# Routing stage of a gated expert kernel: low weight halves by TensorE and ScalarE, logits with x stationary, one-hots with the pairs innermost

## The chip, the cores and the metric

One Trainium2 chip, one core. The metric is the device time of one execution in microseconds (us); lower is better. The engines are PE (TensorE; PEld is its weight load), ACT (ScalarE), DVE (VectorE), POOL (GpSimd) and SP (SyncE, which here only issues DMAs). "Granted clock" is the share of its full clock that PE was given in a stretch: 1.00 is 2.4 GHz and 0.50 is 1.2 GHz.

## The reference, cut to what matters

```python
x = x + tanh(g_xattn[0]) * L0_xattn(layernorm(x), ctx)
x = x + tanh(g_ffn[0])   * L0_ffn(layernorm(x))        # mixture of experts, the stage of this case
x = x + tanh(g_xattn[1]) * L1_xattn(layernorm(x), ctx)
x = x + tanh(g_ffn[1])   * L1_ffn(layernorm(x))

def L0_ffn(x):                       # 4096 tokens of 256, 8 experts, hidden 1024
    probs = softmax(x @ Wg + bg)     # 8 logits a token
    top 2 experts a token, their weights normalised to sum 1
    y_e = gelu(x @ W1[e] + b1[e]) @ W2[e] + b2[e]
    return sum over the two experts of weight * y_e
```

## The kernel before, in words

The kernel runs four blocks one after another; all engines meet at the border of each. Block 1 is the first attention (to 263 us), block 2 the routing stage `gating()` (263 to 370 us, lines 897 to 1158), block 3 the experts (`experts()`, to about 800 us), block 4 the second attention and the low-rank layer. Every weight and activation of the experts is used as a sum of two fp16 numbers, a high part and a low part (the fp32 value less the high part), with the weights scaled by 64 (`WS`). The split of W1 lies inside block 1. The split of W2 lies in the routing stage: W2 is 16 pieces of 128 x 1024 fp32. For each, `w2_hi` (lines 867 to 874) has ACT write the fp16 high part and then scale the raw fp32 piece in place, and `w2_lo` (876 to 879) has POOL subtract the one from the other.

The routing stage itself has two halves. In the first, tokens come in 8 groups of 4 tiles of 128 (`GT` = 4, `NG` = 8). For a group DVE computes means and variances (1054, 1057), POOL the reciprocal roots (940, 942), DVE the normalised rows (1066); ACT writes their fp16 high part (970) and POOL the low part in one instruction of 128 x 1024 (947); SP stores both to the table `xs` in HBM (909). PE transposes the rows in fp32 (996), ACT copies them out (974), and PE multiplies with `wg`, the 8 columns of Wg, as the stationary operand and 256 token columns moving (1010). That gives 8 x 512 logits, which ACT copies (965) and PE turns back to one row per token (1019). `pairs` runs these steps as a loop of two groups a turn on PE and ACT.

The second half starts when all logits are there (semaphore `s_lg`). DVE runs one chain of dependent instructions (each `link` makes DVE wait for its own last result): bias, top two experts (1091 to 1104); PE counts with two matmuls (1031, 1032); DVE turns counts into slot positions (1109 to 1126). Then for each of 8 groups DVE writes one-hot rows of the position's high and low digits for 8 (choice, tile) pairs: `oh_hi` by an equality over 8 x 82 elements (1132), `oh_lo` over 8 x 128 (1135), and `oh_hi` times the token number (1139). Its pairs are outermost, and the two operands compared are each broadcast along one of the dimensions. PE multiplies the pairs up (8 matmuls of 128 x 82 a group, 1038), which yields `slot_token`, the table that the experts gather by. A small tail (1145 to 1158) computes the expert of each tile, the table and the two gate weights.

Loads of W2: SP issues expert 0 early, experts 1 to 3 and the last in between the `xs` writes of the first four groups, and experts 4 to 6 after `s_lg`, since they go where the groups' buffers lay. In the code of before, ACT's first W2 piece comes after all group work; POOL's 16 subtractions come after its group work. The order on each engine is written out by hand and is the program's order.

Of the kernel before, what the change touches and what calls it, by code (L numbers as in the profile page):

```python
# [12 lines left out]
P = 128  # L13
# [9 lines left out]
def flamingo_kernel(nc, a, out):  # L23
# [36 lines left out]
    with ctx:  # L60
# [37 lines left out]
        ident16 = sb("ident16", [P, P], F16)  # L98
        b_row = sb("b_row", [P, D])
# [638 lines left out]
        raw_last2 = view(work, 0, [2, Q2])  # L738
        GT = 4
# [6 lines left out]
        logits_T = wkv1_early[0:E, 0].rearrange("p a b n -> p a (b n)")  # L746
# [20 lines left out]
        iota_lo = view(work, c_o, [P], F16)  # L767
        iota_hi = view(work, c_o + 64, [NH], F16)
        token = view(work, c_o + 64 + NH // 2, [T], F16)

        h_o = c_o + 64 + NH // 2 + T // 2
        oh_lo = view(work, h_o, [2, 2, GT, P], F16)
        oh_hi = view(work, h_o + 2 * GT * P, [2, 2, GT, NH], F16)
# [3 lines left out]
        lohi = view(work, p_o + 6 * T, [2, 2, T], F16)  # L777
# [12 lines left out]
        s_w2 = [sem("w2_first_loaded"), sem("w2_rest_loaded")]  # L790
# [3 lines left out]
        s_wlo = sem("w2_lo")  # L794
        s_gl = sem("gate_inputs_loaded")
# [11 lines left out]
        s_lt = sem("gate_logits_by_expert")  # L807
        s_lc = sem("gate_logits_copied")
# [57 lines left out]

        def w2_hi(act, q):
# [18 lines left out]
        pSlot = banks[:, 6, 0:NH]  # L886
# [10 lines left out]
        def gating():  # L897
            with nc.Block() as block:
                @block.sync
                def _(sp):  # L900
# [4 lines left out]
                    w2_loads(sp, range(1), False, s_w2[0])  # L905
                    for g in range(NG):
                        sp.wait_ge(s_xl, g + 1)
                        sp.wait_ge(s_xh, g + 1)
                        sp.dma_start(xs_t[:, GT * g:GT * (g + 1), :], xs_g[:, g % 2].rearrange("p t s d -> p t (s d)")).then_inc(s_st[g % 2], 16)
                        if g < 4:  # L910
                            w2_loads(sp, range(g + 1, min(g + 2, 4)), g == 3, s_w2[0])
# [3 lines left out]
                    w2_loads(sp, range(4, E - 1), False, s_w2[1])  # L915

                @block.gpsimd
                def _(pool):
                    nc.gpsimd.iota(iota_e, pattern=[[1, E]], base=-E, channel_multiplier=0,
# [6 lines left out]
                    nc.gpsimd.iota(iota_lo, pattern=[[1, P]], base=0, channel_multiplier=0,  # L926
                                   allow_small_or_imprecise_dtypes=True).then_inc(s_gc, 1)
                    nc.gpsimd.iota(iota_hi, pattern=[[1, NH]], base=0, channel_multiplier=0,
                                   allow_small_or_imprecise_dtypes=True).then_inc(s_gc, 1)
                    nc.gpsimd.iota(token, pattern=[[P, T]], base=-T * P // 2, channel_multiplier=1,  # L930
# [5 lines left out]
                    def reciprocal_roots(k, g0, g1):  # L936
                        cols = slice(GT * g0, GT * g1)
                        n = GT * (g1 - g0)
                        pool.wait_ge(s_ag, GT * g1)
                        nc.gpsimd.tensor_tensor(rs_all[:, 1, cols], mv_all[:, cols, 1], eps.to_broadcast([P, n]), ALU.add).then_inc(s_rs, 1)  # L940
                        pool.wait_ge(s_rs, 2 * k + 1)
                        nc.gpsimd.tensor_tensor(rs_all[:, 0, cols], rs_all[:, 1, cols], minus_half.to_broadcast([P, n]), ALU.pow).then_inc(s_rs, 1)
# [6 lines left out]
                    reciprocal_roots(0, 0, 1)  # L949
                    for g in range(NG):  # L950
                        if g + 1 < NG:
                            reciprocal_roots(g + 1, g + 1, g + 2)
                        x_lo(g)
                    for q in range(N2):
                        w2_lo(pool, q)

                @block.scalar
                def _(act):
                    act.wait_ge(s_b1t, 1)
                    nc.scalar.copy(b1_cols[:].rearrange("p e f -> p (e f)"), pB1).then_inc(s_b1, 1)  # L960

                    def logits_copy(g, par):

                        act.wait_ge(s_lt, g + 1)
                        nc.scalar.copy(logits_T[:, par], banks[0:E, 3 + par, :]).then_inc(s_lc, 1)

                    def step(g, par, h):
# [3 lines left out]
                        for pair in range(2):  # L971
                            act.wait_ge(s_tx, 2 * g + (pair + 1))
                            wait(act, s_lt, g - 1)
                            nc.scalar.copy(xT_g[:, par, pair], pGX[:, pair]).then_inc(s_tc, 1)
                        if not isinstance(g, int) or g > 0:
                            logits_copy(g - 1, 1 - par)
                    pairs(act, NG, step)
                    logits_copy(NG - 1, 1)
                    for q in range(N2):
                        w2_hi(act, q)  # L980
                        if q == N2 // 2:
                            act.wait_ge(s_se, 1)
                            nc.scalar.activation(top_v[:, 3, :], top_v[:, 3, :], ACT.Exp).then_inc(s_ex, 1)

                @block.tensor
                def _(pe):
# [3 lines left out]
                    def step(g, par, h):  # L990
# [10 lines left out]
                        if not isinstance(g, int):  # L1001
                            back(g - 2, par)
# [11 lines left out]
                    def back(g, par):  # L1014

                        pe.wait_ge(s_lc, g + 1)
                        for j in range(GT):

                            last = nc.tensor.matmul(banks[:, 2, bass.ds(g * (GT * E) + j * E, E)],
                                                    logits_T[:, par, j * P:(j + 1) * P], ident[0:E, 0:E],  # L1020
                                                    start=True, stop=True)
# [10 lines left out]
                    nc.tensor.matmul(banks[:, 4, 0:NCOL], ones16, sel, start=True, stop=True).then_inc(s_pf, 1)  # L1032

                    def hot(g, par, first=False, last_one=False):
                        pe.wait_ge(s_hot, 2 * g + 2)
                        for k in range(2):
                            for j in range(GT):
                                last = nc.tensor.matmul(pSlot, oh_lo[:, par, k, j, :], oh_hi[:, par, k, j, :],
# [910 lines left out]
```

## Time and profile before

| what | before |
|---|---|
| median of 3 runs (range) | 1287.52 us (1286.69 to 1287.94) |
| the profiled execution | 1288.54 us, of it the span of the trace 1286.8 us |
| busy share PE / DVE / ACT / POOL | 88% / 73% / 52% / 45% |
| mean granted clock of PE | 0.944 |

All times inside the trace are counted from the start of its span. The profiled execution is one more execution beside the three; it took 1.0 us more than their median, and the span is 1.7 us shorter than its own time.

### The profile page before, as it was taken

To read this page: it belongs to the slowest core of one execution; us is meant where nothing else is said; L and a number is where in the kernel's file an instruction comes from. 1 tells how busy PE (TensorE), PEld (TensorE's weight loads), DVE (VectorE), ACT (ScalarE), POOL (GpSimd) and SP (SyncE) were. 2 spreads that over 40 slices of the span, in tenths; PEclk is the share of its full clock that TensorE was granted. 3 is DMA by queue.
4 is the path that set the end of the run, shared out by engine and by line. 5 is a ranking of instruction groups with operands and counts; after the bars stand their busy time and mean duration, and the time that the engine had idled before them with its cause. 6 is when DMAs were issued, how large, how long until landed. Compare 5 with 4: busy or idle time off the path is not lost. (4 is left out here: it accounts for less than half of the span.)

```text
span 1286.8 us, 29530 instructions
## 1 busy us (share of the span) xinstructions
PE 1136.8 (88%) x8932; PEld 910.2 (71%) x8933; DVE 937.3 (73%) x1836; ACT 668.2 (52%) x1799; POOL 577.0 (45%) x664
## 2 busy tenths in 40 slices
PE   6699999975049999999999999896899999977897
PEld 4478888843039989888988888694677777754443
DVE  4799999887965555555555555265899999976997
ACT  2499999837513323233323333253566666645775
POOL 4677777557611111111111111125899999730100
PEclk9799999978559999999999999998899999989999
DMA  5250000065012211111111112303111111000001
GB/s 169 83 172 10 1 1 1 1 204 189 0 50 87 57 45 49 49 49 49 49 49 45 48 45 48 103 20 67 34 34 34 33 34 34 17 1 1 34 33 66
DMA packets 51178, 67.33 MB, mean 52 GB/s; under 512 B 6708, under 2 KB 41648, under 8 KB 50993
## 3 DMA queue, kind: packets, MB, share of 16 engines
q1 hardware_dynamic: 44209, 47.69, 11.5%
q0 software_dynamic: 6912, 18.88, 5.4%
q8 instruction: 35, 0.57, 0.2%
q14 instruction: 22, 0.18, 0.0%
HBM read 47.95 MB, written 18.61 MB: 52 GB/s over the span
## 5 line engine op out<-in xcount | busy, mean ns | idle before, releaser
L1299 ACT ACTIVATE work<-banks,b_cols 128x256 f32<-128x256 f32 x312 | 131.0, 471 | 300.1 <-PE banks L1237 300.1
L572 ACT ACTIVATE work<-banks,nmax 128x77 f32<-128x77 f32 x1024 | 228.9, 388 | 0.2
L1237 PE MATMUL banks<-work,region_a 128*128 128x256 f16 x1872 | 225.7, 274 | 0.9 <-DVE work L1310 0.9
L691 PE MATMUL banks<-region_b,work 128*128 128x256 f16 x1920 | 222.3, 274 | 3.3 <-DVE x_res L511 3.3
L1252 PE MATMUL banks<-region_b,work 128*128 x1872 | 223.3, 273 | 0.0
L691 PEld LDWEIGHTS banks<-region_b,work 128*128 128x128 f16 x1920 | 188.8, 98 | 26.2 <-DVE work L499 2.9
L1237 PEld LDWEIGHTS banks<-work,region_a 128*128 x1872 | 183.9, 98 | 23.9 <-issue 1.2
L1252 PEld LDWEIGHTS banks<-region_b,work 128*128 128x128 f16 x1872 | 181.5, 98 | 20.3
L1317 DVE CAST work<-work 128x512 f16<-128x512 f32 x156 | 66.2, 424 | 151.7 <-ACT work L1299 151.5
L625 POOL TENSOR_TENSOR work<-work,srec 128x1232 f32<-128x1232 f32 x64 | 143.9, 2248 | 42.5 <-DVE srec L545 42.5
L1203 POOL COPY idx_ring<-slot_token 128x2 int32 (+1 forms) x41 | 7.5, 183 | 334.0 <-PE banks L1226 307.4
L580 ACT ACTIVATE work<-banks 128x1280 f16<-128x1280 f32 x64 | 79.3, 1239 | 107.9 <-PE banks L673 106.3
L656 PE MATMUL banks<-region_a,work 128*128 128x462 f16 (+1 forms) x576 | 114.6, 345 | 11.4 <-DVE work L551 7.3
L476 DVE TENSOR_REDUCE smax<-banks 128x6 f32<-128x462 f32 (+1 forms) x192 | 107.9, 574 | 21.1 <-PE banks L656 19.0
L1319 DVE TENSOR_TENSOR work<-work 128x512 f16<-128x512 f32 x156 | 108.0, 692 | 5.4
L499 DVE SCALAR_TENSOR_TENSOR work<-banks,work 128x1280 f16<-128x1280 f32 x64 | 94.5, 1477 | 3.9 <-ACT work L580 3.9
L656 PEld LDWEIGHTS banks<-region_a,work 128*128 128x128 f16 x576 | 56.1, 100 | 53.2 <-DVE work L551 11.3
L528 DVE TENSOR_REDUCE ssum<-work 128x16 f32<-128x1232 f32 x64 | 91.5, 1429 | 1.6 <-ACT work L572 1.6
L1210 POOL DMA_INDIRECT work<-xs,idx_ring x80 | 78.2, 977 | 30.8 <-issue 30.8
L673 PE MATMUL banks<-ident,work 128*128 128x128 f32 x640 | 85.8, 283 | 6.8 <-DVE work L499 5.1
L673 PEld LDWEIGHTS banks<-ident,work 128*128 128x128 f32 x640 | 75.5, 147 | 18.3 <-POOL work L625 8.8
L656 PE MATMUL banks<-region_b,work 128*128 128x308 f16 (+2 forms) x384 | 65.4, 310 | 9.2 <-DVE work L551 4.9
(223 smaller groups left out, 1729.9 us busy)
## 6 DMA issues: line engine op xcount, KB each, us to landing
ys<-work SPq DMA_DIRECT2D x39, 256.0 KB, 2.1
region_a<-in_L_ffn_W SPq DMA_DIRECT2D x31, 256.0 KB, 2.9
region_b<-in_L_ffn_W SPq DMA_DIRECT2D x7, 1024.0 KB, 8.1
x_res<-in_x SPq DMA_DIRECT2D x4, 1024.0 KB, 11.0
xs<-region_b SPq DMA_DIRECT2D x8, 512.0 KB, 3.7
out<-x_res SPq DMA_DIRECT2D x8, 512.0 KB, 2.9
wkv_early<-in_L_xattn_w_kv SPq DMA_DIRECT2D x6, 256.0 KB, 3.4
work<-xs,idx_ring POOLq DMA_INDIRECT x80, 2.8
```

Source lines behind the costliest of these rows:

```text
L476: nc.vector.tensor_reduce(smax[:, par, h0:h0 + n], pS[:, b, 0:n * SK].rearrange("p (h k) -> p h k", h=n), AX, ALU.max).then_inc(max_done, 1)
L499: nc.vector.scalar_tensor_tensor(out=PT[:, par, 1].rearrange("p j n -> p (j n)"), in0=pT, scalar=PS, in1=PT[:, par, 0].rearrange("p j n -> ...
L528: nc.vector.tensor_reduce(ssum[:, par, :], S[:, par, 0:HK].rearrange("p (h k) -> p h k", k=SK), AX, ALU.add).then_inc(sum_done, 1)
L572: nc.scalar.activation(S[:, par, h * SK:(h + 1) * SK], pS[:, b, at:at + SK], ACT.Exp, bias=nmax[:, par, h:h + 1], scale=softmax_scale).the ...
L625: nc.gpsimd.tensor_tensor(z, z, srec[:, par, :].unsqueeze(2).to_broadcast([P, H, SK]), ALU.mult).then_inc(nrm_done, 1)
L656: last = nc.tensor.matmul(banks[:, 1 + bank, o0:o1], xT[:, par, px, cc, :], Gof(pg, batch, cc)[:, g0:g0 + o1 - o0], start=(n == 0), stop=( ...
L673: last = nc.tensor.transpose(pT[:, j * P:(j + 1) * P], S[:, odd, j * P:(j + 1) * P], ident[:])
L691: last = nc.tensor.matmul(pO, PT[:, par, pp, j, :], VW[:, pv, b2, j, :], start=(n == 0), stop=(n == 3 * J - 1))
L1237: last = nc.tensor.matmul(banks[:, b, (f % 2) * TT:(f % 2) * TT + TT], wA[:, bass.ds(e, 1), o:o + P].rearrange("p a m -> p (a m)"), xgT[:, ...
L1252: last = nc.tensor.matmul(pY[:, s, :], hh[:, b, ph, k, s * P:(s + 1) * P], wB[:, bass.ds(e, 1), o:o + D].rearrange("p a m -> p (a m)"), st ...
L1299: nc.scalar.activation(hf[:, b % 2, k * TT:(k + 1) * TT], banks[:, b, k * TT:(k + 1) * TT], ACT.Gelu, bias=b1f[:, bass.ds(e * FC + (2 * b ...
L1319: nc.vector.tensor_tensor(h_lo, hf[:, b % 2, :], h_hi, ALU.subtract).then_inc(s_lo, 1)
```

## The change: what it does

1. W2's low halves: POOL no longer takes part. PE forms the difference of a piece in PSUM, half a piece (512 columns) at a time: an fp32 matmul with the identity on the raw piece, and an fp16 matmul with minus identity over 64 (`minus_ident`, new, made by POOL) on the high part, added in the same bank. ACT copies it out with scale 64 as fp16 (two instructions of 128 x 512). ACT's in-place scaling is gone. Pieces 0 to 3 are done in the iterations of groups 4 to 7, 4 to 8 after the last logits, 9 to 12 after the two counting matmuls, 13 to 15 between the one-hot matmuls.
2. Logits: x transposed is the stationary operand and `wg` (8 columns) moves, so that the result has one row per token at once; the copy by ACT and the turning back by PE are gone.
3. POOL's low part of x is four instructions of 128 x 256 for one of 128 x 1024; the addition of eps moves from POOL to DVE.
4. One-hots: the 8 pairs are the innermost dimension of `oh_lo`, `oh_hi` and of their constants (`iota_lo`, `iota_hi`, now written out over the pairs by POOL). So every operand of the three DVE instructions has step 1 innermost, and the operands of the one-hot matmuls have step 8 elements (16 bytes).
5. SP loads experts 0 and 1 first, 2 after group 0, 3 and the last after group 1; experts 4 to 6 still come after `s_lg`. The four instructions of the gate weights move to the start of the experts' block. PE's and ACT's loops are written out.

```diff
         def w2_hi(act, q):
-            act.wait_ge(s_w2[0], 16 * 5)
-            if q >= 8:
-                act.wait_ge(s_w2[1], 16 * 3)
-
-            wait(act, s_wlo, q - 1)
+            w2_loaded(act, q)
             nc.scalar.activation(piece_b16[:, q, 0, :], w2_raw(q), ACT.Copy, scale=WS).then_inc(s_whi, 1)
-            nc.scalar.activation(w2_raw(q), w2_raw(q), ACT.Copy, scale=WS).then_inc(s_whi, 1)
-
-        def w2_lo(pool, q):
-            pool.wait_ge(s_whi, 2 * q + 2)
-            nc.gpsimd.tensor_tensor(piece_b16[:, q, 1, :], w2_raw(q), piece_b16[:, q, 0, :],
-                                    ALU.subtract).then_inc(s_wlo, 1)
+
+        def w2_difference(pe, q):
+
+            w2_loaded(pe, q)
+            for k in range(2):
+                cols = slice(k * BANK, (k + 1) * BANK)
+                wait(pe, s_wlo, 2 * (q - 1) + k + 1)
+                nc.tensor.matmul(banks[:, 6 + k, :], ident[:], w2_raw(q)[:, cols], start=True, stop=False)
+                pe.wait_ge(s_whi, q + 1)
+                nc.tensor.matmul(banks[:, 6 + k, :], minus_ident[:], piece_b16[:, q, 0, cols],
+                                 start=False, stop=True).then_inc(s_wd, 1)
+
+        def w2_lo(act, q):
+            for k in range(2):
+                act.wait_ge(s_wd, 2 * q + k + 1)
+                nc.scalar.activation(piece_b16[:, q, 1, k * BANK:(k + 1) * BANK], banks[:, 6 + k, :], ACT.Copy,
+                                     scale=WS).then_inc(s_wlo, 1)
...
                     def x_lo(g):
                         pool.wait_ge(s_xh, g + 1)
                         wait(pool, s_st[g % 2], 16 * (g // 2))
-                        nc.gpsimd.tensor_tensor(xs_g[:, g % 2, :, 1, :], xn_g[:, g % 2], xs_g[:, g % 2, :, 0, :],
-                                                ALU.subtract).then_inc(s_xl, 1)
...
+                        for j in range(GT):
+                            nc.gpsimd.tensor_tensor(xs_g[:, g % 2, j, 1, :], xn_g[:, g % 2, j], xs_g[:, g % 2, j, 0, :],
+                                                    ALU.subtract).then_inc(s_xl, 1)
...
+                    for g in range(NG):
+                        step(g, g % 2, g // 2)
+                        q = g - NG + W2_EARLY
+                        if q >= 0:
+                            w2_hi(act, q)
+                        if q >= 1:
+                            w2_lo(act, q - 1)
+                    for q in range(W2_EARLY, N2):
                         w2_hi(act, q)
-                        if q == N2 // 2:
+                        w2_lo(act, q - 1)
+                        if q == W2_MORE + 1:
...
-                            for c in range(C):
-                                last = nc.tensor.matmul(banks[0:E, 3 + par, pair * 2 * P:(pair + 1) * 2 * P], wg[:, c, :],
-                                                        xT_g[:, par, pair, c, :], start=(c == 0), stop=(c == C - 1))
-                        last.then_inc(s_lt, 1)
...
+                            for j in range(2):
+                                at = bass.ds(g * (GT * E) + (2 * pair + j) * E, E)
+                                for c in range(C):
+                                    last = nc.tensor.matmul(banks[:, 2, at], xT_g[:, par, pair, c, j * P:(j + 1) * P],
+                                                            wg[:, c, :], start=(c == 0), stop=(c == C - 1))
                         last.then_inc(s_lg, 1)
-                    pairs(pe, NG, step)
+                    pe.wait_ge(s_mi, 1)
+                    for g in range(NG):
+                        step(g, g % 2, g // 2)
+                        if g > NG - W2_EARLY:
+                            w2_difference(pe, g - NG + W2_EARLY - 1)
                     product(NG - 1, 1)
-                    back(NG - 2, 0)
-                    back(NG - 1, 1)
+                    for q in range(W2_EARLY - 1, W2_MORE):
+                        w2_difference(pe, q)
 
                     pe.wait_ge(s_se, 2)
                     pe.wait_ge(s_gc, 4)
                     sel = sel16.rearrange("p t e -> p (t e)")
                     nc.tensor.matmul(banks[:, 3, 0:NCOL], tri, sel, start=True, stop=True).then_inc(s_pf, 1)
                     nc.tensor.matmul(banks[:, 4, 0:NCOL], ones16, sel, start=True, stop=True).then_inc(s_pf, 1)
...
+                    for q in range(W2_MORE, W2_LATE):
+                        w2_difference(pe, q)
...
+                                last = nc.tensor.matmul(pSlot, oh_lo[:, par, :, k * GT + j], oh_hi[:, par, :, k * GT + j],
+                                                        start=g == 0 and k == 0 and j == 0,
+                                                        stop=g == NG - 1 and k == 1 and j == GT - 1)
                         last.then_inc(s_hm, 1)
...
+                    for g in range(NG):
+                        hot(g, g % 2)
+                        if W2_LATE + g < N2:
+                            w2_difference(pe, W2_LATE + g)
...
+                        def here(v, n):
+
+                            return v[:, bass.ds(g, 1)].rearrange("p a k j -> p a (k j)").to_broadcast([P, n, PER_G])
                         wait(dve, s_hm, g - 1)
...
-                        nc.vector.tensor_tensor(oh_lo[:, par], iota_lo.unsqueeze(1).unsqueeze(1).to_broadcast([P, 2, GT, P]),
-                                                lohi[:, 0, :, four].unsqueeze(3).to_broadcast([P, 2, GT, P]),
+                        nc.vector.tensor_tensor(oh_lo[:, par], iota_lo, here(lohi[:, 0], P),
                                                 ALU.is_equal).then_inc(s_hot, 1)
```

`W2_EARLY, W2_MORE, W2_LATE` are 5, 9 and 13. `w2_loaded` makes PE and ACT wait for the load of the piece: pieces 0 to 3, pieces 4 to 7 with 14 and 15, and pieces 8 to 13, each on a semaphore of its own.

## Rows read from the trace of the kernel before

**Rows 1.** Busy time by stretch: window, length, PE, PEld, DVE, ACT, POOL, granted clock, DMA share, GB/s.

```profile
278.00:283.00 5.00, 4.14 (x29) 2.67 (x27) 4.96 (x14) 3.50 (x7) 3.38 (x3) 1.00 0.96 322
283.00:288.00 5.00, 5.00 (x22) 2.38 (x21) 4.93 (x17) 2.41 (x5) 3.38 (x3) 0.66 1.02 321
...
308.00:327.00 19.00, 0.26 (x2) 0.13 (x2) 18.27 (x14) 16.76 (x19) 18.69 (x9) 0.57 0.53 166
...
346.00:369.00 23.00, 5.83 (x64) 4.33 (x64) 22.80 (x32) 0.00 (x0) 0.00 (x0) 0.50 0.00 0
```

**Rows 2.** The longest wait of PE in the routing stage: total us, times, longest us.

```profile
PE banks L1038 <- DVE work L1139: 34.5, 8, 21.1
```

**Rows 3.** Timeline of DVE, the chain: start, duration, line, shapes [idle before <-releaser].

```profile
307.63 0.42 DVE L1091 TENSOR_TENSOR work<-banks,work 128x256 f32<-128x256 f32 x1 [7.77 <-PE banks L1019]
...
308.54 2.17 DVE L1096 TENSOR_TENSOR work<-work 128x256 f32<-128x256 f32 x1
...
326.27 0.41 DVE L1104 TENSOR_TENSOR work<-work 128x256 f16<-128x256 f32 x1
327.38 2.00 DVE L1109 TENSOR_TENSOR_SCAN work<-work,banks 128x32 f32<-128x32 f32 x8 [0.70 <-PE banks L1032]
...
330.81 0.17 DVE L1111 TENSOR_SCALAR work<-work 128x8 int32<-128x8 int32 x1
331.02 2.00 DVE L1112 CAST work<-work 128x8 f32<-128x8 int32 x1
```

**Rows 4.** Timeline of POOL: the W2 subtractions, one x subtraction, one constant.

```profile
264.24 0.24 POOL L926 IOTA work<- 128x128 f16 x1
...
279.07 2.12 POOL L947 TENSOR_TENSOR region_b<-region_b 128x1024 f16<-128x1024 f32 x1 [1.77 <-ACT region_b L970]
...
308.31 31.09 POOL L878 TENSOR_TENSOR region_b<-region_b 128x1024 f16<-128x1024 f32 x14 [5.17 <-ACT region_b L874]
```

**Rows 5.** Timeline of DVE: normalised rows of groups 0 and 3, statistics, one-hots, tail.

```profile
266.94 1.35 DVE L1066 TENSOR_SCALAR region_b<-x_res,work 128x256 f32<-128x256 f32 x4
...
277.01 1.39 DVE L1054 BATCH_NORM_STATS2 work<-x_res 128x6 f32<-128x256 f32 x4
...
278.73 3.26 DVE L1066 TENSOR_SCALAR region_b<-x_res,work 128x256 f32<-128x256 f32 x4
...
345.65 0.84 DVE L1132 TENSOR_TENSOR work<-work 128x656 f16<-128x656 f16 x1
346.41 1.22 DVE L1135 TENSOR_TENSOR work<-work 128x1024 f16<-128x1024 f16 x1
...
366.77 0.47 DVE L1145 TENSOR_TENSOR work<-work 1x312 f32<-1x312 f32 x1
...
369.46 0.19 DVE L1158 TENSOR_TENSOR topw<-topw,work 128x32 f32<-128x32 f32 x1
376.57 0.69 DVE L1310 COPY work<-banks 128x1024 f16<-128x1024 f16 x1 [6.92 <-PE banks L1226]
```

**Rows 6.** Timeline of PE: transposes, logits, turning back, one-hot matmuls.

```profile
268.35 1.97 PE L996 MATMUL banks<-ident,region_b 128*128 128x128 f32 x8 [1.24 <-DVE region_b L1066]
...
287.59 1.09 PE L996 MATMUL banks<-ident,region_b 128*128 128x128 f32 x8
288.62 1.89 PE L1010 MATMUL banks<-region_b,work 128*8 128x256 f32 x8
...
305.64 1.95 PE L1019 MATMUL banks<-ident,wkv_early 8*128 8x8 f32 x16
...
348.44 0.73 PE L1038 MATMUL banks<-work 128*128 128x82 f16 x8 [21.09 <-DVE work L1139]
```

**Rows 7.** Timeline of ACT: copies from PSUM, a W2 piece, the next block's first instruction.

```profile
297.06 1.06 ACT L974 COPY region_b<-banks 128x512 f32<-128x512 f32 x2
...
306.23 1.05 ACT L873 ACTIVATE region_b<-region_b 128x1024 f16<-128x1024 f32 x1
...
370.15 1.28 ACT L136 ACT_TABLE_LOAD   x1 [28.64 <-PEq L898]
```

More of the change, by code:

```diff
@@ L98, in flamingo_kernel @@
         ident16 = sb("ident16", [P, P], F16)
+        minus_ident = sb("minus_ident", [P, P], F16)
         b_row = sb("b_row", [P, D])
@@ L766, in flamingo_kernel @@
         c_o = i_o + NCOL + 6 * T
[L767 to L773, printed above, removed]
+        PER_G = 2 * GT
+        iota_lo = wkv1_early[:, 0, 0].rearrange("p s n -> p (s n)").bitcast(F16).rearrange("p (n q) -> p n q", q=PER_G)
+        iota_hi = wkv1_early[:, 0, 1].rearrange("p s n -> p (s n)").bitcast(F16)[:, 0:NH * PER_G].rearrange("p (n q) -> p n q", q=PER_G)
+        token = view(work, c_o, [NG, 2, GT], F16)
+        h_o = c_o + T
+        oh_lo = view(work, h_o, [2, P, PER_G], F16)
+        oh_hi = view(work, h_o + 2 * GT * P, [2, NH, PER_G], F16)
         p_o = h_o + 2 * GT * (P + NH)
@@ L776, in flamingo_kernel @@
         lohi_i = view(work, p_o + 2 * T, [2, 2 * T], I32)
-        lohi = view(work, p_o + 6 * T, [2, 2, T], F16)
+        lohi = view(work, p_o + 6 * T, [2, NG, 2, GT], F16)
         t_o = p_o + 8 * T
@@ L885, in flamingo_kernel @@
         pB1 = banks[:, 5, 0:E * FC]
-        pSlot = banks[:, 6, 0:NH]
+        pSlot = banks[:, 0, 0:NH]
         xs_t = xs.rearrange("(t p) d -> p t d", p=P)
@@ L914, in _ @@
                     sp.wait_ge(s_lg, NG)
-                    w2_loads(sp, range(4, E - 1), False, s_w2[1])
+                    w2_loads(sp, range(4, E - 1), False, s_w2[2])
                 @block.gpsimd
                 def _(pool):
+                    nc.gpsimd.tensor_scalar(minus_ident[:], ident16[:], -1.0 / WS, None, ALU.mult).then_inc(s_mi, 1)
                     nc.gpsimd.iota(iota_e, pattern=[[1, E]], base=-E, channel_multiplier=0,
@@ L946, in x_lo @@
                         wait(pool, s_st[g % 2], 16 * (g // 2))
[L947 to L949 removed]
+                        for j in range(GT):
+                            nc.gpsimd.tensor_tensor(xs_g[:, g % 2, j, 1, :], xn_g[:, g % 2, j], xs_g[:, g % 2, j, 0, :],
+                                                    ALU.subtract).then_inc(s_xl, 1)
+                    reciprocal_roots(0)
                     for g in range(NG):
                         if g + 1 < NG:
[L952 removed]
+                            reciprocal_roots(g + 1)
                         x_lo(g)
[L954 to L955 removed]
                 @block.scalar
@@ L972, in step @@
                             act.wait_ge(s_tx, 2 * g + (pair + 1))
-                            wait(act, s_lt, g - 1)
+                            wait(act, s_lg, g - 1)
                             nc.scalar.copy(xT_g[:, par, pair], pGX[:, pair]).then_inc(s_tc, 1)
[L975 to L979, printed above, removed]
+                    for g in range(NG):
[6 more added lines that the diff above has]
+                    for q in range(W2_EARLY, N2):
                         w2_hi(act, q)
-                        if q == N2 // 2:
+                        w2_lo(act, q - 1)
+                        if q == W2_MORE + 1:
                             act.wait_ge(s_se, 1)
                             nc.scalar.activation(top_v[:, 3, :], top_v[:, 3, :], ACT.Exp).then_inc(s_ex, 1)
+                    w2_lo(act, N2 - 1)
                 @block.tensor
@@ L1032, in _, with hot @@
                     nc.tensor.matmul(banks[:, 4, 0:NCOL], ones16, sel, start=True, stop=True).then_inc(s_pf, 1)
-                    def hot(g, par, first=False, last_one=False):
+                    for q in range(W2_MORE, W2_LATE):
+                        w2_difference(pe, q)
+                    def hot(g, par):
                         pe.wait_ge(s_hot, 2 * g + 2)
@@ L1037, in hot @@
                             for j in range(GT):
-                                last = nc.tensor.matmul(pSlot, oh_lo[:, par, k, j, :], oh_hi[:, par, k, j, :],
-                                                        start=first and k == 0 and j == 0,
-                                                        stop=last_one and k == 1 and j == GT - 1)
+                                last = nc.tensor.matmul(pSlot, oh_lo[:, par, :, k * GT + j], oh_hi[:, par, :, k * GT + j],
+                                                        start=g == 0 and k == 0 and j == 0,
+                                                        stop=g == NG - 1 and k == 1 and j == GT - 1)
                         last.then_inc(s_hm, 1)
-                    hot(0, 0, first=True)
-                    hot(1, 1)
-                    with pe.Fori(1, NG // 2 - 1) as i:
-                        for par in range(2):
-                            hot(2 * i + par, par)
-                    hot(NG - 2, 0)
-                    hot(NG - 1, 1, last_one=True)
+                    for g in range(NG):
+                        hot(g, g % 2)
+                        if W2_LATE + g < N2:
+                            w2_difference(pe, W2_LATE + g)
                 @block.vector
@@ L1337, in tile @@
                         hidden(i, 3)
+                    dve.wait_ge(s_ex, 1)
+                    nc.vector.tensor_scalar(top_v[:, 4, :], top_v[:, 3, :], 1.0, None, ALU.add).then_inc(s_gw, 1)
+                    dve.wait_ge(s_gw, 1)
+                    nc.vector.reciprocal(top_v[:, 5, :], top_v[:, 4, :]).then_inc(s_gw, 1)
+                    dve.wait_ge(s_gw, 2)
+                    nc.vector.tensor_scalar(topw[:, 0, :], top_v[:, 5, :], gscale[:, 1:2], None, ALU.mult).then_inc(s_gw, 1)
+                    dve.wait_ge(s_gw, 3)
+                    nc.vector.tensor_tensor(topw[:, 1, :], topw[:, 0, :], top_v[:, 3, :], ALU.mult).then_inc(s_gw, 1)
                     dve.wait_ge(s_b2, 16)
```

73 lines of the change are left out of this document (31 added, 42 removed).

## The prediction

> **What bounds the kernel now.** I read the busy time by stretch first, for the whole routing stage (263 to 370 us, one twelfth of the span), then the timeline of each engine in it. The stage has two limits. Up to 308 us several engines are full at once: DVE 4.96 of 5 us in one stretch, PE 5.00 of 5 in the next [rows 1]. After the last logits PE has 0.26 us of work in 19 us, and DVE is full to the end of the stage; PE waits 34.5 us for it [rows 1, 2]. So from 307.63 on, the path is DVE's chain, and ACT and POOL, which split W2 beside it, end at about 342 us with some 28 us to spare. The next block begins at 370.15, right behind DVE's last instruction [rows 5, 7].
>
> DVE's chain is itself mostly waiting. An elementwise instruction over 128 x 256 with both inputs in SBUF shows 2.17 us, and one over 128 x 8 shows 2.00, while the same kinds take 0.41 to 0.42 and 0.17 when they are let through [rows 3]. POOL in that time runs subtractions of 31.09 / 14 = 2.2 us each, back to back [rows 4]. The slow ones of DVE last as long as one of POOL's, so I read that each waits out one subtraction. Taking POOL off W2 takes that away, and that is the gain; the rest of the sum is what PE's order puts in its place.
>
> **The sum.** I follow the new order from the start of the stage and compare the end of DVE's work with 369.65 us, where it ends now [rows 5].
>
> Start. POOL must write its constants over the pairs: 1024 and 656 elements for 128 and 82. One of 128 takes 0.24 us [rows 4]; in proportion they would cost 1.7 and 1.1 us more, with a fixed share in the 0.24 less. I take 1.2 for both and 0.3 for `minus_ident`; less the addition that leaves POOL and the time it waits for DVE now, the first root comes about 0.8 us later.
>
> Groups 0 to 3. DVE sets the pace. Statistics of a group take 1.72 us (277.01 to 278.73), normalised rows 1.35 when free and 3.26 beside POOL's one subtraction of 2.12 [rows 4, 5]; now 4.7 us a group. The added small addition is 0.2. With four subtractions of a quarter, DVE waits for the rest of one (0.55) if it then gets its four instructions through in a row, and for up to all that is left (1.6) if the two take turns: 3.8 to 4.9 us a group. That back-to-back DVE instructions go through is what the one at 326.27 shows: it ran in 0.41 right behind a blocked one, with POOL's next subtraction due [rows 3]. I take 4.0 to 4.2, so that PE begins group 4 at 286 for 287.59 now.
>
> Groups 4 to 7. Here PE takes over. A group is transposes 1.09 (1.0 without loop code), the logits, and a W2 piece. Logits with x stationary are 8 fp32 products of 8 columns, two passes each: the nearest row is the turning back, 16 such passes, set by the weight load, in 1.95 [rows 6]. It replaces 1.89 + 1.0. A W2 piece: two halves of one fp32 product over 512 columns and one fp16 of 512. Four fp32 products of 256 columns take 1.89, so one of 512 is 0.9 to 0.95; the fp16 half as many cycles a pass and one pass for two, 0.22. A piece is 2.3 us, at a bound of 4.5 at the lower clock, since the cold transposes take 1.97 for 1.09 [rows 6]. Group: 1.0 + 1.95 + 2.25 = 5.2; four of them and the last logits: 286 + 20.8 + 1.95 = 308.8. So the first half gains nothing: the last logits come at 308.5 to 309 for 307.6. What ACT has in a group (1.05 + 1.06 + 1.05 + 1.06 = 4.2 [rows 7]) fits under 5.2.
>
> First chain, and the counts. DVE now needs for twelve instructions over 128 x 256 12 x 0.45 (0.42 and a gap), one small one and the sum: 6.0 for 19.05 us; it is done at 314.8. But the two counting matmuls stand in PE's queue behind pieces 4 to 8. Beyond a piece's 2.3 on PE, ACT must do a high part and two copies (1.0 + 1.06), and their interleaving makes it 2.4: pieces 4 to 7 end at 318. Piece 8 is in the load that begins with the last logits; that load keeps the DMAs busy for 0.53 x 19 = 10.1 us [rows 1], to 318.7, ACT then makes its high part before it releases the banks of piece 7, and PE ends piece 8 at 322.7. Of the 13 us taken from the chain the counts get 4: 323.3 for 327.38. This is where most of the first gain goes.
>
> Second chain. 18.27 us now (327.38 to 345.65). Free: scans 2.04, six small at 0.20, seven over 128 x 256 at 0.45, one of them with a turned input 0.2 more, five casts and integer steps at 0.23: 7.7. The one-hots begin at 331.0 for 345.65. PE's pieces 9 to 12 (9.6 us) end at 332.9.
>
> One-hots. Now 0.75 + 1.13 + 0.75 = 2.64 us a group, one element a cycle. No row shows an fp16 equality with packed operands. The bounds are today's 2.64 and what an fp16 copy of 1024 elements shows: 0.69 for 1.22 [rows 5], which gives 0.41 + 0.60 + 0.41 = 1.43. I take 1.43, since every operand now has the copy's layout innermost. DVE may write group g + 2 only after the matmuls of g. PE: hot 0.73 [rows 6], piece 2.35, three times: hots 0 to 3 end at 333.7, 336.8, 339.9, 342.9; from there DVE is the limit: groups 5, 6, 7 end at 344.4, 345.8, 347.3. The matmuls' 16-byte steps are not in the trace: between 0.4 for eight (today's at the full clock) and 1.97 (eight cold fp32 ones), I take today's 0.73.
>
> Tail: 366.77 to 368.66 today, 1.9 us; the gate weights' 1.0 us lies in the next block where DVE waits 6.92 us anyway [rows 5]; uncovered it would cost that 1.0. DVE ends at 347.3 + 1.9 = 349.2, and the next block starts 0.5 later, at 349.7 for 370.15: **20.5 us less**. PE and ACT are done before. The other blocks have the same instructions; I cost them at 0 (bounds -1 and +2, the experts' first steps at the lower clock as now).
>
> The profiled execution would be 1288.5 - 20.5 = 1268.0; it ran 1.0 above the median, so the median is forecast at **1267 us**.
>
> **A rule against the change.** The page SBUF — State Buffer of the Trainium skill, in the section on the DMA port swizzle, says that SBUF is read in lines of 16 bytes and that accesses need two hits a line for full bandwidth. The one-hot matmuls would have one hit a line. Whoever follows it expects rival A below; the trace has no fp16 operand with such a step and so shows neither.
>
> **Rivals.**
> A. The stepped operands make the one-hot matmuls the limit. At 1.97 a group: hot and piece 4.3 three times, then 1.97 five times, 333.0 + 12.9 + 9.9 = 355.8; the table is ready 7 us later, 1274. For it: each matmul loads 128 stationary columns in steps. Against it: PE has slack in the last groups. Chance 17%.
> B. The one-hots stay at one element a cycle (runs of 8 too short, or the broadcast in the middle): 331.0 + 8 x 2.64 = 352.1, 5 us later, 1272. Chance 8%.
> C. POOL's quarters and DVE take turns, 4.9 us a group: PE starts group 4 at 288.5, 2.5 us later, all of it carried through: 1269.5, inside the forecast's own range.
> D. The other side: PE at 1.2 GHz. The clock fell to 0.66 in one full stretch and was 1.00 in the one before; it is 0.50 in the one-hots [rows 1]. Then a group with a piece is 2.0 + 3.9 + 4.5 = 10.4 us, the last logits come at 331.5, pieces 4 to 8 end at 354, 9 to 12 at 373, and the stage ends near 396: 26 us more, 1313. It decides from about half of PE's work in these 60 us at the low clock. Against it: PE's gaps almost vanish, and it had 1.00 in a stretch in which it was busy 4.14 of 5 us. Slower than before at 3%; half of it, 1275 to 1284, another 5%.
> E. The change does not do what it says: DVE waited for something else than POOL. Then the counts come 4.1 and the second chain 10.6 us later than forecast: 1282. The equal lengths speak against it; 2%.
>
> **How the numbers follow.** The forecast with its own range 1261 to 1271 (last logits 3 us early or late, 1.3 us from hots at the full clock, 0.2 us a piece) has 65%. A, B and the milder D stretch it upwards. Range for 8 in 10: 1260 to 1278. What this kernel's measurements can tell from no change is about 0.2%, 2.6 us. Faster: all but D in full and a part of what is unnamed, 0.95; same 0.02; slower 0.03.
>
> **What would show it.** Right: no DVE instruction over 128 x 256 in the chain above 0.5 us; last logits within 3 us of 308; counts at 321 to 325 with PE, not DVE, late; one-hot instructions of 0.5 and 0.7; stage end 347 to 353. Wrong: hots above 1.4 us a group (A), one-hot equality of 1.2 (B), granted clock under 0.8 between 290 and 340 (D), chain instructions still at 2 us (E). The forecast falls as a whole if the stage ends after 357 or before 343.

## The result and the profile after

The changed kernel takes 1280.85 us (median of 5; 1280.01 to 1282.32) against 1287.94 for the kernel before (5 runs). The ratio is 0.9946, 95% interval 0.9932 to 0.9961: 7.1 us faster. The forecast was 1267, range 1260 to 1278. The sign was right and the size was not: 20.5 us were expected. The measured time lies where the forecast had the milder half of rival D (1275 to 1284, 5%).

The profiled execution has a span of 1278.3 us for 1286.8. The stage, from DVE's first instruction to ACT's table load in the next block, takes 99.7 us (262.19 to 361.84) for 106.7 (263.50 to 370.15). The span is 8.5 us shorter: 7.0 in the stage, 1.3 ahead of it, in a block with the same instructions, and 0.2 behind it. The stage begins anywhere from 261.9 to 264.9 us in the profiles shown here. All comparisons below are therefore by times from the stage's start.

Busy time by stretch in the changed kernel (window, length, PE, PEld, DVE, ACT, POOL, granted clock, DMA share, GB/s), the answer to [rows 1]:

```profile
278.00:283.00 5.00, 5.00 (x26) 5.00 (x26) 4.92 (x16) 2.23 (x4) 4.38 (x6) 0.50 1.06 353
283.00:288.00 5.00, 5.00 (x25) 5.00 (x26) 4.93 (x15) 3.16 (x4) 3.73 (x6) 0.50 1.05 354
...
293.00:298.00 5.00, 5.00 (x11) 2.55 (x12) 1.38 (x4) 1.38 (x2) 2.45 (x4) 0.50 0.31 105
298.00:303.00 5.00, 5.00 (x31) 3.83 (x30) 0.00 (x0) 3.85 (x6) 2.65 (x5) 0.92 0.02 3
...
323.00:328.00 5.00, 0.95 (x3) 0.10 (x1) 0.00 (x0) 0.90 (x1) 0.00 (x0) 0.82 0.72 228
328.00:333.00 5.00, 4.21 (x6) 1.63 (x7) 0.00 (x0) 2.67 (x5) 0.00 (x0) 0.50 0.00 0
```

PE is full from 278 on and has half its clock to about 298; the clock rises about when the first W2 piece (294.09 to 298.5) has run. It falls again in the hole at 323 to 328.

Timeline of DVE in the changed kernel, for [rows 3] and [rows 5]:

```profile
314.99 0.42 DVE L1100 TENSOR_TENSOR work<-banks,work 128x256 f32<-128x256 f32 x1 [9.60 <-PE banks L1023]
...
315.91 0.42 DVE L1105 TENSOR_TENSOR work<-work 128x256 f32<-128x256 f32 x1
...
320.59 0.42 DVE L1113 TENSOR_TENSOR work<-work 128x256 f16<-128x256 f32 x1
333.51 2.00 DVE L1118 TENSOR_TENSOR_SCAN work<-work,banks 128x32 f32<-128x32 f32 x8 [12.50 <-PE banks L1039]
...
335.96 0.17 DVE L1121 CAST work<-work 128x8 f32<-128x8 int32 x1
...
341.31 0.50 DVE L1146 TENSOR_TENSOR work<-wkv_early,work 128x656 f16<-128x656 f16 x1
341.73 0.68 DVE L1148 TENSOR_TENSOR work<-wkv_early,work 128x1024 f16<-128x1024 f16 x1
...
347.80 0.50 DVE L1146 TENSOR_TENSOR work<-wkv_early,work 128x656 f16<-128x656 f16 x1 [1.85 <-PE banks L1047]
```

The chain runs as forecast: 0.42 for 2.17 us, 0.17 for 2.00. But it starts at 314.99, and then DVE stands 12.50 us until the counts come. Later it waits 1.85 us for PE in each of three groups.

Timeline of PE in the changed kernel, for [rows 6]:

```profile
280.79 3.42 PE L1023 MATMUL banks<-work,region_b 128*128 128x8 f32 x16
...
299.55 1.85 PE L1023 MATMUL banks<-work,region_b 128*128 128x8 f32 x16
...
328.79 2.04 PE L886 MATMUL banks<-region_b,ident 128*128 128x512 f32 x2 [4.84 <-ACT region_b L894]
...
346.26 1.37 PE L1047 MATMUL banks<-work 128*128 128x82 f16 x8
347.46 1.04 PE L886 MATMUL banks<-work,ident 128*128 128x512 f32 x2
```

A group's logits take 3.42 us at the half clock and 1.85 at the full one. Piece 8 starts after 4.84 us without work. A set of eight one-hot matmuls takes 1.37 us (1.20 to the next start) at the full clock, where [rows 6] has 0.73 at the half, with operands that have no step.

Timeline of ACT and of POOL in the changed kernel, the wait for piece 8's load and the constants:

```profile
327.10 1.06 ACT L878 ACTIVATE region_b<-region_b 128x1024 f16<-128x1024 f32 x1 [4.67 <-DMA region_b<-in_L_ffn_W]
```

```profile
263.59 1.93 POOL L943 IOTA wkv_early<- 128x1024 f16 x1
265.48 1.28 POOL L945 IOTA wkv_early<- 128x656 f16 x1
```

### The profile page after: what moved, and what is told of

The parts are those of the page before. It is cut to its first block and busy times, and to the rows that moved or that the text cites. A ratio compares the mean times of both kernels' runs of the same rounds, so it can differ in the third digit from the quotient of the medians.

```text
span 1278.3 us, 29658 instructions
## 1 busy us (share of the span) xinstructions
PE 1175.0 (92%) x9028; PEld 937.9 (73%) x9029; DVE 899.9 (70%) x1845; ACT 665.7 (52%) x1807; POOL 546.0 (43%) x665
## 5 line engine op out<-in xcount | busy, mean ns | idle before, releaser
L657 PEld LDWEIGHTS banks<-region_a,work 128*128 128x128 f16 x576 | 56.1, 99 | 53.5 <-DVE work L552 11.6
```

Source lines behind the costliest of these rows:

```text
L657: last = nc.tensor.matmul(banks[:, 1 + bank, o0:o1], xT[:, par, px, cc, :], Gof(pg, batch, cc)[:, g0:g0 + o1 - o0], start=(n == 0), stop=( ...
```

## The experiments

All times in the table are us from the stage's start in one execution, the profiled one; "last logits" is the start of DVE's first instruction on them. The ratio is against the kernel before and rests on all executions. Executions of one kernel differ by 2 to 14 us, so small differences between rows can be those of the execution.

| kernel | last logits | scans (counts there) | one-hots | next block | ratio (95%) |
|---|---|---|---|---|---|
| before | 44.1 | 63.9 | 82.2 | 106.7 | 1 |
| changed | 52.8 | 71.3 | 79.1 | 99.7 | 0.9946 (0.9932 to 0.9961) |
| e1 old logits | 53.2 | 71.3 | 79.1 | 99.7 | 0.9951 (0.9933 to 0.9968) |
| e2 filler | 47.2 | 65.2 | 72.9 | 93.5 | 0.9903 (0.9878 to 0.9928) |
| e3 counts first | 52.9 | 62.1 | 69.9 | 97.6 | 0.9931 (0.9904 to 0.9957) |
| e4 one-hots only | 46.0 | 65.7 | 84.2 | 100.1 | 0.9962 (0.9945 to 0.9980) |
| e5 filler and counts | 53.3 | 62.5 | 70.3 | 98.0 | 0.9892 (0.9865 to 0.9919) |
| e6 two innermost | 46.9 | 56.1 | 63.9 | 85.0 | 0.9878 (0.9845 to 0.9911) |
| e7 logits only | 48.0 | 65.6 | 83.8 | 108.3 | 1.0010 (0.9989 to 1.0031) |
| e8 W2 only | 50.9 | 68.4 | 76.0 | 99.6 | 0.9963 (0.9951 to 0.9976) |
| e9 | 47.1 | 58.8 | 66.6 | 89.1 | 0.9875 (0.9852 to 0.9897) |
| e10 step only | 52.7 | 71.4 | 79.2 | 95.9 | 0.9920 (0.9896 to 0.9943) |
| e11 balanced | 45.0 | 54.2 | 62.0 | 83.2 | 0.9825 (0.9808 to 0.9841) |

My theory after the result: three delays in PE's queue ate the gain (the low clock in the groups, the counts behind a piece whose load is late, the stepped one-hot operands). The rivals are in each expectation.

**e7, logits only**, on the kernel before:

```diff
-  matmul(banks[0:E, 3 + par, ...], wg[:, c, :], xT_g[:, par, pair, c, :])   # 4 a group, then copy and back
+  matmul(banks[:, 2, at], xT_g[:, par, pair, c, j * P:(j + 1) * P], wg[:, c, :])   # 8 a group
```

> The kernel before with the logits alone changed (x transposed stationary, 8 columns of Wg moving; no copy by ACT, no turning back). Theory 1 (products with 8 moving columns leave PE's clock low): 0.50 through the groups, each group 1.95 + 3.42 = 5.4 us of PE for DVE's 4.7, the last logits 2 to 5 us later than now although PE has less to do, and the time 1289 to 1292. Theory 2 (the low clock in the changed kernel came from the longer start or the W2 pieces): the clock rises by 280 as before, the last logits come 3 us earlier, 1284.

Busy time by stretch, logits only:

```profile
278.00:283.00 5.00, 5.00 (x25) 5.00 (x26) 4.97 (x15) 2.82 (x4) 3.38 (x3) 0.50 1.04 352
288.00:293.00 5.00, 5.00 (x25) 5.00 (x26) 4.97 (x17) 2.22 (x3) 3.92 (x4) 0.50 1.04 330
298.00:303.00 5.00, 5.00 (x25) 5.00 (x26) 0.00 (x0) 2.12 (x3) 2.71 (x2) 0.50 0.31 105
```

PE is full and stays at 0.50, where before had 1.00 in each of these three stretches (0.66 between the first two, [rows 1]). The last logits come 3.8 us later with less work. The time is the same within the interval; the execution traced was one of the longer ones (1292.55 us, median 1289.14). The clock does not hang on that one execution: the mean over the whole program is 0.929 to 0.939 in all ten, and 0.942 to 0.951 in the 19 of the kernel before. The first theory holds in that the new logits leave the clock low with no W2 piece involved. Which property of the new products does it was not separated.

**e1, old logits** in the changed kernel (the reverse of that diff).

> The changed kernel with the old way to the logits (wg stationary, 256 token columns moving, copy by ACT, turning back by PE); all else as changed. Theory 1 (the clock): in the changed kernel PE's clock stays at 0.50 from 268 to 298 us although PE is busy 5.00 of 5 us, because the products with 8 moving columns leave it low; before, with 256 moving columns, it rose by 278. Then here the clock is near 1.00 from about 278 on, the pieces of groups 4 to 7 take 2.2 us each, and the last logits come at 308 to 311 us for 314.9; the stage ends 4 to 6 us earlier, 1275 to 1277. Theory 2 (no clock effect, the order of ACT and PE delays the groups): the clock rises at the same place and the last logits come at 315 or later, since PE has 0.3 us more work a group.

Busy time by stretch, old logits:

```profile
283.00:288.00 5.00, 5.00 (x31) 2.99 (x30) 4.60 (x15) 3.94 (x7) 4.53 (x7) 1.00 1.07 345
```

The clock half of the theory held (1.00 from 283 to 328; 0.67 in the stretch before). The time half did not. The old way asks more of PE: its logits and their way back took 1.89 + 1.05 us a group at the full clock, where the new ones take 1.85 there and 3.42 at the half. So the four groups with a W2 piece took 6.0 us each instead of 4.8, and the last logits stayed at 53. So with either way the last logits come some 8 us behind the forecast's 45.3. Part of that is neither clock nor work but the start (e8 below). The time, 1282.26 us, lies above the 1275 to 1277 expected.

**e2, filler**:

```diff
+ if g < 4:
+     for _ in range(4):
+         matmul(banks[:, 7, :], ident16[:], wA[:, 0, 0:BANK], start=True, stop=True)   # result unused
```

> The changed kernel with four fp16 matmuls of 512 columns added after each of groups 0 to 3 (they compute nothing that is used: high parts of W1 times the identity into a bank that is overwritten). Theory 1 (the clock is low because too little streams through PE): the added work of 1.7 us a group at the low clock pays for itself, the clock reaches 1.00 by about 280, the products of a group fall from 3.42 to 1.85 us and the last logits come at 308 to 312 for 314.9. Theory 2 (the low clock has nothing to do with what PE runs): the clock stays 0.50 to 298 and the last logits come 3 to 7 us later than 314.9.

Timeline of PE with the filler:

```profile
278.97 1.85 PE L1023 MATMUL banks<-work,region_b 128*128 128x8 f32 x16
...
288.50 1.85 PE L1023 MATMUL banks<-work,region_b 128*128 128x8 f32 x16
```

Work that nobody uses made the stage 6.2 us shorter: logits at 1.85 us, last ones at 47.2 for 52.8. That prices the clock in the changed kernel, less the time of the fillers themselves.

**e3, counts first**: `W2_MORE, W2_LATE = 8, 9` for 9, 13.

> The changed kernel with the two counting matmuls ahead of W2 piece 8, and pieces 9 to 15 between the one-hot matmuls (W2_MORE 8, W2_LATE 9 for 9 and 13). Theory 1 (the counts wait in PE's queue behind a piece whose load lands at 327): DVE's wait of 12.5 us ahead of its scans falls to about 1 us, its chain ends at 330, and then PE is the limit: eight pieces of 2.2 us and eight one-hot sets of 1.2 to 1.4 us after 328.8 end at 357 to 359 for 360.6; 1277 to 1279. Theory 2 (DVE's chain sets the end, as the forecast had it): the whole 12 us come off, the stage ends at 349 to 351 and the time is 1269 to 1271.

DVE's wait fell from 12.5 to 3.2 us and the one-hots began 9.2 us earlier, but the stage ended only 2.1 us earlier. From piece 8 to the end of the one-hots PE has no gap above 0.3 us, so the first theory holds in this: behind the load PE is the limit, not DVE. Its 1 us for the wait was too little. The wait that remained is the counts behind pieces 4 to 7.

**e4, one-hots only**, on the kernel before.

> The kernel before with the one-hots alone changed (8 pairs innermost, constants written out by POOL); POOL still subtracts W2. The three instructions take 0.50, 0.68 and 0.49 us for 0.83, 1.22 and 0.83, 1.43 a group for 2.64: 9.7 us off the stage, 1278. If the stepped operands of the matmuls cost what the changed kernel shows (eight in 1.2 to 1.4 us at the full clock, 0.73 before at the half), they cost more here at the half clock, up to 2.4 us a group: then PE is the limit and only 2 to 3 us come off, 1285.

One-hots to the next block: 15.9 us for 24.5, so the layout is worth 8.6 us. POOL's long constants took 2 us at the start and left 6.5. Timeline of PE, two sets in one line:

```profile
351.82 2.85 PE L1039 MATMUL banks<-work 128*128 128x82 f16 x16 [0.31 <-DVE work L1143]
```

A set took 1.43 us in pairs of groups at the half clock and set the pace at 1.57 a group, 0.14 above DVE. The price of up to 2.4 us that the expectation put on the half clock did not come true: a set with steps takes nearly the same at either clock (1.20 to the next start at the full one).

**e8, W2 only** (with the quartered subtraction and the new loads).

> The changed kernel with old logits and old one-hots, so W2's low parts by PE and ACT, with the quartered subtraction of x and the new loads, against before. The forecast's theory (DVE's chain waits for POOL's subtractions, and this goes): every instruction of the chain over 128 x 256 takes 0.42 to 0.43 us. From the runs so far: last logits at 53 us from the stage's start less 2 us of constants, counts behind piece 8, one-hots of 2.64 us a group: 51 + 18.2 + 7.8 + 21.1 + 1.9 + 0.8 = 101 to 103 us for 106.7, 1282 to 1284. Rival (the one-hots at the full clock hide behind PE's late pieces, so that old ones cost nothing): 98 us.

99.6 us, between the theory's 101 to 103 and the rival's 98, and the same as the whole change: the other two parts together gave nothing on top of it. The one-hots were 3.1 us slower than in the changed kernel (23.6 for 20.5, at DVE's 2.64 a group), but the last logits came at 50.9 for 52.8 and the scans at 68.4 for 71.3. Against e1, which differs in the one-hots and their constants alone, PE's first transposes start at 5.4 us for 7.6 and the last logits come 2.3 us earlier: the long constants delay the whole first half by that much. This run also shows a set without steps at the full clock, timeline of PE:

```profile
341.70 0.48 PE L1066 MATMUL banks<-work 128*128 128x82 f16 x8 [1.42 <-DVE work L1167]
342.02 1.09 PE L888 MATMUL banks<-region_b,ident 128*128 128x512 f32 x2
```

**e5, filler and counts**.

> Both earlier edits on the changed kernel: the four unused fp16 matmuls of 512 columns after each of groups 0 to 3, and the counts ahead of piece 8 with pieces 9 to 15 between the one-hots. Theory 1 (two separate delays: the low clock 6.1 us, the counts behind a waiting piece 2.1 us, each as measured alone): the stage from DVE's first instruction to the next block's table load takes 91.4 us for 99.7, the time is 1272 to 1273. Theory 2 (they are the same delay seen twice, since both end in PE waiting for the load): no better than the filler alone, 93.5.

In the profiled execution neither outcome: the filler did not hold the clock. Timeline of PE, e5:

```profile
279.07 1.85 PE L1023 MATMUL banks<-work,region_b 128*128 128x8 f32 x16
...
284.18 3.42 PE L1023 MATMUL banks<-work,region_b 128*128 128x8 f32 x16
```

The clock fell by 282.4, behind 0.6 us without work at 281.8, and the logits were as late as without the filler (53.3). That gap alone does not explain it: e2 had the same 0.63 us there, with its next transposes (1.09 us) and logits (1.87) still at the full clock, and e9 kept 1.00 over gaps of 1.05 and 0.84 us. What made the clock fall is not shown. Its four executions spread from 1270.2 us (mean granted clock 0.969) to 1277.2 (0.961), those of e6 from 1262.7 (0.969) to 1276.2 (0.958): the shorter time has the higher clock. The execution traced was the longest for e5 and the shortest for e6, so most of the 13 us between their rows is not the layout's; their medians are 5.7 us apart (1275.48 and 1269.75).

**e6, two innermost**, on e5:

```diff
- PER_G = 2 * GT;  oh_lo: [2, P, PER_G];      matmul(pSlot, oh_lo[:, par, :, k * GT + j], oh_hi[:, par, :, k * GT + j])
+ PER_G = 2;       oh_lo: [2, GT, P, 2];      matmul(pSlot, oh_lo[:, par, j, :, k], oh_hi[:, par, j, :, k])
```

> As the kernel with both edits, and the one-hots with two of the eight pairs innermost for all eight, so that PE reads them with a step of 2 elements (4 bytes) for 8 (16 bytes), and POOL writes 256 and 164 constant elements for 1024 and 656. Theory 1 (the 16-byte step is what makes eight one-hot matmuls take 1.2 us at the full clock, where 0.73 was seen at the half): they fall to 0.4 to 0.7 us, DVE's three instructions stay at 0.50, 0.68 and 0.49, the start of the groups comes 2 us earlier, and the stage takes 83 to 86 us for 91.4; 1265 to 1268. Theory 2 (any step is as slow, or the fp32 pieces beside them are the cause): 1.2 us as before and 1.5 to 2 us gained by the shorter constants alone, 89.5. Third outcome: runs of two are too short for DVE's double rate and its instructions take 0.83 and 1.22 again.

Timeline of PE with two innermost:

```profile
330.44 0.48 PE L1050 MATMUL banks<-work 128*128 128x82 f16 x8
330.76 1.09 PE L886 MATMUL banks<-region_b,ident 128*128 128x512 f32 x2
```

and of DVE:

```profile
328.15 0.68 DVE L1151 TENSOR_TENSOR work<-wkv_early,work 128x1024 f16<-128x1024 f16 x1
```

A set takes 0.32 us to the next start for 1.20, with DVE still at 0.68, and the same 0.32 as without any step (e8). So the step of 16 bytes was the cause, at 0.88 us a set; which of the two operands pays was not separated. The stage took 85.0 us in the shortest of four executions; the median time, 1269.75, lies above the 1265 to 1268 of the first theory. The page SBUF — State Buffer of the Trainium skill (section on the DMA port swizzle) asks for two accesses to each line of 16 bytes; a step of 4 bytes has four, one of 16 has one. By that rule the trace agrees: 0.32 us and 1.20. The same note lets 8 elements of bf16, which have the size of the fp16 ones here, be stepped over for free; that is the step of the changed kernel, and there the trace differs, so the measurement decides.

**e10, step only**, that layout alone on the changed kernel.

> The changed kernel with two of the pairs innermost for eight, nothing else. Theory (the step of 16 bytes costs 0.86 us a set on PE, and POOL's long constants 2 us at the start): sets of 0.34 us for 1.2, a set and a piece 2.5 for 3.36; the stage takes 4 x 0.9 us less at the one-hots and up to 2 less at the start, 94 to 97 us for 99.7; 1275 to 1278. Rival (DVE's 1.43 us a group is the limit there, PE's sets hide): 1 us or less.

Timeline of PE and of POOL:

```profile
346.90 0.48 PE L1047 MATMUL banks<-work 128*128 128x82 f16 x8
264.95 1.53 POOL L943 IOTA wkv_early<- 128x256 f16 x1
```

One-hots to the next block 16.6 us for 20.5, and the stage in 95.9 as expected. The last logits did not move (52.7): that half of the expectation fell. The shorter constants hardly took less time, 1.53 + 1.01 us for 1.93 + 1.28, so PE's first transposes came only 0.4 us earlier. The median time, 1279.81, lies above the 1275 to 1278 expected.

**e9** joined these with six fillers a group, `W2_EARLY` 4 and sixteen fillers behind the counts.

> The version that the runs point to: two of the pairs innermost; counts ahead of piece 8, pieces 9 to 15 between the one-hots; six unused fp16 matmuls of 512 columns after each of groups 0 to 4, and sixteen after the counts, while PE waits for piece 8; W2 pieces from group 5 on instead of group 4 (W2_EARLY 4), so that five pieces lie in the wait for the load. Theory (the end is last logits, plus 11.4 us of load, plus eight pieces and one-hot sets): last logits at 45 us from the stage's start for 47, piece 8 in 2.2 us for 3.6, the stage in 80 to 83 us for 85.0, and with the clock held through the groups less spread between runs: 1263 to 1266. Rival (the pieces in groups 4 to 7 are what holds the clock up): with one fewer the clock falls between groups, logits at 50 or later, 1270.

The clock held through the groups (1.00 from 278 on), and the stage took 89.1 us for 85.0 in e6. Timeline of ACT, e9:

```profile
291.80 1.04 ACT L979 CAST region_b<-region_b 128x1024 f16<-128x1024 f32 x1 [5.75 <-DMA xs<-region_b]
```

and of PE:

```profile
331.93 0.73 PE L1052 MATMUL banks<-work 128*128 128x82 f16 x8 [3.82 <-DVE work L1156]
332.46 2.06 PE L886 MATMUL banks<-region_b,ident 128*128 128x512 f32 x2
```

Neither theory: a store of `xs` stood behind 3 MB of W2 loads, and the first one-hot set now waited for DVE, with the clock gone for the piece behind it.

**e11, balanced**, mends these:

```diff
-                        if g < 2:
-                            w2_loads(sp, range(g + 2, g + 3), g == 1, s_w2[1])
+                        if g in (2, 4):
+                            w2_loads(sp, range(g // 2 + 1, g // 2 + 2), False, s_w2[1])
+                        if g == 6:
+                            w2_loads(sp, range(0), True, s_w2[1])
```

with `W2_EARLY, W2_MORE, W2_LATE = 4, 7, 11` and eight fillers between pieces 7 and 8.

> e9 with three places mended where its trace showed new waits: the loads of experts 2, 3 and the last go out after groups 2, 4 and 6 (ACT's high part of x in group 4 waited 5.75 us for a store of xs that stood behind 3 MB of loads); counts after piece 6; pieces 7 to 10 before the one-hots, eight unused matmuls between 7 and 8, the rest between the one-hots (W2_MORE 7, W2_LATE 11; hot 0 had waited 3.8 us for DVE and the clock had fallen). Theory (the stage is last logits, load, then PE's rest): last logits at 45 us from the start for 47.1, no wait of ACT for a store above 1 us, the stage in 80 to 83 us for 89.1 in e9 and 85.0 in e6; 1262 to 1266. Rival (DVE or PE sets the groups' pace, not the store): logits at 47 again, 84 to 86 us.

Last logits at 45.0, stage 83.2 us (0.2 above the range given), time 1265.32 us (1263.56 to 1267.95): 1.75% under the kernel before and the best of all. All its logits take 1.85 us. It still runs fillers whose result nobody uses; a real piece in their place was not tried.

## Why the prediction was wrong, step by step

The forecast had the stage in 86.2 us (263.5 to 349.7); it takes 99.7. The 13.4 us by its own steps:

- **Groups, last logits at 45.3: measured 52.8, +7.5 us. This is the step that failed most.** About 5.5 of it is the clock, the rest the start (below). It priced the logits at 1.95 us from a row at the full clock and transposes at 1.0. Both run at 0.50 until the first W2 piece: 3.42 and 1.74, so PE is the limit from group 1 on, not from group 4. Rival D named the low clock but got 8% in all, because "PE's gaps almost vanish"; its sign, a clock under 0.8 between 290 and 340, came true in part (0.50 from 293 to 298 and from 328 to 333). e7 shows PE without a gap at 0.50 from its second set of transposes to its last logits. With fillers in the first groups the last logits came at 47.2 (e2), and with their order mended at 45.0 (e11).
- **Logits to counts, 14.5 us: measured 18.5, +4.0.** That the counts stand behind piece 8 and its load was in the forecast. The load was mis-sized by 2.0 (11.4 from the first issue at 315.67 to ACT at 327.10, plus the issue 0.7 after the last logits; the forecast had 10.1 from the logits), and behind 4.84 us of idle PE the clock was at 0.50, so that piece 8 took 4.3 us for 2.3.
- **Chains, 6.0 and 7.7 us: measured 6.0 and 7.8. Right**, and with them the claim that each slow instruction had waited out a subtraction of POOL. But of the 13 us that the first chain lost, DVE gives back 12.5 in a wait.
- **One-hots to the end, 18.7 us: measured 20.5, +1.8.** DVE at 1.43 a group was right to 0.01. A set on PE was taken at 0.73 and is 1.20 (rival A's mechanism, below its price of 1.97). It counts where sets and pieces alternate: 3.36 us for 3.08. The forecast's choice of today's 0.73 was the term mis-sized: that row has no step and the half clock; at the full one it is 0.32 without a step.
- **Start**: the two long constants were taken at 1.2 us more and cost 2.8 (1.93 + 1.28 for 0.24 + 0.21). PE's first transposes came 2.8 us later after the stage's start (7.6 for 4.9) where 0.8 was taken, so about 2 of the 7.5 us above are this term; e1 against e8 shows 2.3 carried through to the last logits. With quarters, a group's normalised rows took 2.34 to 2.51 us for 3.26, and DVE's pace was 4.3 to 4.5 us, near the 4.0 to 4.2 taken.
- **W2 piece**: 2.3 us on PE taken, 2.15 measured at the full clock. **Gate weights** in the next block: free, as forecast; they end at 362.97 and DVE then waits 5.26 us.
- The chances left too little to the low clock. The sum took the transposes, the logits and every W2 piece at the full clock, and D got 8%, although only one of the four stretches in [rows 1] shows 1.00.

## What to carry to other kernels

When a change moves work onto TensorE, price each product at both clock levels, and take a busy PE as no proof of the full one: ask what it was running when the clock last rose. When a stall goes from one engine, read the queue of the engine that answers it: here the counts stood behind a piece that waited for a load, and the freed time became a wait. In a layout that one engine writes and another reads, look for the smallest run that gives the writer its rate; two elements were enough for DVE and left PE a step of 4 bytes.

## What the runs showed of the hardware that was not expected

- PE at half clock through 38.7 us of gapless fp32 transposes and logits (e7, 273.4 to 312.1), and at the full one after fp16 matmuls of 512 columns were put between the groups (e2).
- Eight matmuls of 128 x 82 fp16 with both operands at a step of 16 bytes: 1.20 us start to start at the full clock and 1.43 a set at the half (e4); at a step of 4 bytes or none, 0.32 at the full.
- POOL's constants with a repeated innermost dimension: 1.93 us for 1024 elements in runs of eight, 1.53 for 256 in runs of two, 0.24 for 128 without repeats.
- DVE's fp16 equality over 1024 elements runs in 0.68 us with runs of eight (one input broadcast in an outer dimension) and with runs of only two elements (both inputs broadcast in outer ones).
- Back-to-back DVE instructions are held up less by POOL's quarter subtractions than by one whole: four normalised rows in 2.34 us beside four subtractions of 2.65 in all, for 3.26 beside one of 2.12 and 1.35 beside none.
